# Moving the transposes of the attention's output between the two state products

### Which function is being tuned?

```python
latent = silu(rmsnorm(x, ln_w) @ w_comp)
q, k, v = split(latent @ w_qkv)             # 12 heads of 16
q_f, k_f = elu(rope(rmsnorm(q))) + 1, elu(rope(rmsnorm(k))) + 1
kv_input = einsum('blhd,blhe->blhde', k_f, v) * gate * dt
kv_states = cumsum(kv_input / (df + 1e-8), axis=1) * df
z_states = cumsum(k_f * dt / (df + 1e-8), axis=1) * df
out = einsum('blhd,blhde->blhe', q_f, kv_states) / clip(sum(q_f * z_states), 1e-5)
x = x + rmsnorm(out, memn_w) @ w_proj * silu(latent @ w_outgate)
return x + silu(rmsnorm(x) @ w1) * (rmsnorm(x) @ w2) @ w3
```

### What was edited?

In TensorE's list of a period, the products of the first state, `a.state(0)`, stand ahead of the wait for `h2_done` and of the transposes `b.att_t()`, and the products of the second, `a.state(1)`, behind them. No instruction is added or taken away, and no other engine's list changes.

```diff
                 if a:
                     a.scores(1)
+                if a:
+                    a.state(0)
                 if b:
                     if t:
                         t.wait(h2_done)
                     b.att_t()
                 if a:
-                    a.state(0)
                     a.state(1)
                 if b:
                     b.project()
```

### Where does the old version spend its time?

One profiled execution on the slowest core, in us unless ns is written; L12 is line 12 of the kernel. 1 busy time (PEld: TensorE's weight loads), 2 busy tenths in 40 slices (PEclk: granted clock), 3 DMA queues, 4 the chain that ended last, 5 costly groups with the idle time before them and its releaser, 6 DMA issues. The chain is left out here.

```text
span 2088.5 us, 46697 instructions
## 1 busy us (share of the span) xinstructions
PE 1906.6 (91%) x15392; PEld 1649.6 (79%) x15392; DVE 1344.0 (64%) x4451; ACT 1156.4 (55%) x2670; POOL 761.4 (36%) x702
## 2 busy tenths in 40 slices
PE   3899479999999999999999999972999999999997
PEld 3897267777777777777777777752999999999997
DVE  4222458988889898989898989842444444444442
ACT  2554346666666666666676766622545454454542
POOL 4100011343434343444444444431344443444444
PEclk9999759999999999999999999985999999999999
DMA  9862300111111111111111111115778878787884
GB/s 249 161 132 60 75 9 18 30 33 29 33 29 33 29 33 29 33 29 33 29 33 29 33 29 33 34 30 152 175 185 183 190 176 194 173 195 178 187 186 91
DMA packets 211702, 187.47 MB, mean 90 GB/s; under 512 B 52532, under 2 KB 192792, under 8 KB 211544
## 3 DMA queue, kind: packets, MB, share of 16 engines
q1 hardware_dynamic: 179480, 157.11, 28.3%
q0 software_dynamic: 32112, 29.23, 9.7%
HBM read 140.31 MB, written 48.09 MB: 90 GB/s over the span
## 5 line engine op out<-in xcount | busy, mean ns | idle before, releaser
L1633 POOL DMA_INDIRECT out<-task_out,task_ids x159 | 266.5, 1676 | 390.8 <-DVE task_out L1566 334.9
L1675 PE MATMUL psum<-task_w,task_hidden 128*128 128x192 f32 x1908 | 318.9, 326 | 0.5 <-DVE task_out L1564 0.5
L1675 PEld LDWEIGHTS psum<-task_w,task_hidden 128*128 128x128 f32 x1908 | 308.9, 190 | 0.8 <-issue 0.8
L1176 POOL DMA_INDIRECT dispatched<-rows,dest x192 | 220.0, 1146 | 106.7 <-issue 55.2
L1342 PE MATMUL psum<-back_t,w 96*128 96x273 f32 x1024 | 249.3, 396 | 2.5 <-ACT back_t L1039 2.5
L1342 PEld LDWEIGHTS psum<-back_t,w 96*128 96x128 f32 x1024 | 194.6, 191 | 52.3 <-ACT qk L995 7.9
L1592 ACT ACTIVATE task_w_hi<-task_w 128x768 fp32r<-128x768 f32 x106 | 83.8, 838 | 258.0 <-DMA task_b<-expert_b 258.0
L1602 ACT ACTIVATE task_hidden<-psum,task_b 128x384 f32<-128x384 f32 x318 | 182.2, 580 | 78.9 <-PE psum L1664 77.8
L1139 POOL TENSOR_TENSOR v_ext<-v,gate_tmp 91x576 f32<-91x576 f32 x32 | 37.3, 1165 | 406.1 <-DVE gate_tmp L710 406.1
L1564 DVE TENSOR_TENSOR task_out<-psum,task_b 128x192 f32<-128x192 f32 x159 | 56.8, 358 | 147.2 <-PE psum L1675 147.2
L352 PE MATMUL psum<-w_class,pixels_t 128*128 128x192 f32 (+1 forms) x840 | 140.6, 334 | 11.9 <-DVE pixels_t L255 11.9
(11 more groups left out here) (217 smaller groups left out, 4506.5 us busy)
## 6 DMA issues: line engine op xcount, KB each, us to landing
task_w<-in_ffn_w SPq DMA_DIRECT2D x53, 576.0 KB, 4.3
task_w<-in_ffn_w SPq DMA_DIRECT2D x53, 384.0 KB, 4.5
task_w<-in_ffn_w SPq DMA_DIRECT2D x106, 192.0 KB, 4.5
pixels<-in_x SPq DMA_DIRECT2D x28, 672.0 KB, 12.1
task_rows<-dispatched SPq DMA_DIRECT2D x53, 288.0 KB, 3.4
h<-tokens SPq DMA_DIRECT2D x34, 204.8 KB
h_again<-tokens SPq DMA_DIRECT2D x34, 204.8 KB
out<-h SPq DMA_DIRECT2D x32, 204.8 KB
```

The lines of the kernel that those rows point to most:

```text
L1176: PO.indirect_dma_start(out=mem.xs, out_offset=bass.IndirectOffsetOnAxis(ap=di[:, t.lane, q, j:j + 1], axis=0), in_=row[:, t.lane, j, q, : ...
L1633: nc.gpsimd.indirect_dma_start(out=out, out_offset=bass.IndirectOffsetOnAxis(ap=ids[:, u % 4, q:q + 1], axis=0), in_=ys[:, p, q, :], in_of ...
L1675: last = MM(DOWN[q % 2][:, 0:D], hid[:, p, m, q * 128:(q + 1) * 128], w2[:, p, m, :], start=(m == 0), stop=(m == NM - 1))
```

### How fast was the old version?

| what | value |
|---|---|
| median of three runs | 2089.86 us |
| profiled execution, its own time | 2090.61 us |
| its span | 2088.5 us |
| granted TensorE clock, mean | 0.961 |
| TensorE busy | 1906.6 us (91%) |
| VectorE busy | 1344.0 us (64%) |
| ScalarE busy | 1156.4 us (55%) |
| GpSimd busy | 761.4 us (36%) |
| TensorE in 300 to 1340 us | 1012.47 us busy, clock 0.99 |

### What happened to the run time?

Run time went up by 1.0%.

The changed kernel takes 2110.07 us, the median of three runs (2108.85, 2110.07 and 2121.71), against 2089.86 before: a ratio of 1.0105 with a 95% interval of 1.0057 to 1.0153. It is slower, by about 20 us. The highest of the three runs also had the lowest mean granted clock, 0.952 against 0.957 and 0.958; it has no profile, so where it lost another 11.6 us is not shown.

The account below looks back on a forecast made before the run. The prediction took TensorE to bound the stage between 230 and 1,340 us. A mean of 0.43 us over 29 periods, +12.5 us with nothing given back, on 2089.86 us gave 2102.0 us, between 2095.0 and 2107.0.

Parts of the forecast that it names:

- The steady term: TensorE idles until v_ext: stretch starts +0.61 and +0.25 us later in alternating periods, mean 0.43, +12.5 us over 29.
- Nothing gave it back: TensorE's other waits are small or at the edges, VectorE's chain moves along, the transposes' copy stays covered.
- the sum over the edges: Whole stage: only the 29 periods waiting for h2 counted, +12.5 us; other waits called small or only at the edges.
- the other side: If v_ext arrives by the second scores' issue, first state fills h2's wait, 29 times 0.69 us: about 2,070 us; faster 0.07.
- premise that TensorE bounds this stage: Between 230 and 1,340 us TensorE has little idle time; its recurring wait is for h2, 29 times, 19.9 us.

### Why the prediction had the right cause and too small a sum

The main cause of the loss is that TensorE now waits for `v_ext`, the weighted values that GpSimd makes, with nothing in hand. The first state's products need `v_ext`, which GpSimd ended at 837.30 us in one period of the changed kernel, when VectorE had completed `h2`, which the transposes need, at 836.69. Before, the transposes filled the time until `v_ext` came; after, they stand behind the products that wait for it. Between 230 and 1,360 us TensorE waited 20.4 us for `h2` and 0.5 us for `v_ext` before, and 34.5 us for `v_ext` after. With the old order and only this wait added, the kernel took 2107.66 us, 18.85 us above the kernel before in runs beside it, where the change took 20.2 us more: the wait makes nearly the whole loss, and the order little or none. About 12.5 us of the loss is the wait in every period, and 7.9 us is TensorE's clock, which the wait kept at half for longer in one early period.

- **The steady term was right.** The forecast put the first state's start behind `v_ext`, at +0.61 and +0.25 us in two kinds of period, a mean of 0.43 and 12.5 us over 29 periods. Measured between the starts of `v_ext` in the two traces: +0.50 and +0.35 us in turn, the mean again 0.43, and 12.46 us over 29 periods. The misses of 0.1 us in the two kinds cancel, so that the mean came out so exactly is in part luck.
- **Nothing gave it back, as forecast.** The loop runs through TensorE's products and VectorE's list to the next `v_ext`, so every later start moved along. The copy of the transposes stayed hidden: it ended at 839.41 us, and the projection began at 839.96.
- **The step that failed was the sum over the edges, which had no term for the clock.** The forecast counted the 29 periods with a wait for `h2` and put the others at nothing. In the first period in which a sequence reaches the back, the stage of the transposes, the clock is still at half, 1.2 GHz. Before, TensorE went from the second scores to the transposes without a gap, and the clock was full from about 312 us on. The change puts 0.50 us of idle there, and the clock stayed at half until about 328 us: one period grew from 36.30 to 44.18 us, +7.88 us. Together with 12.46 and a difference of 0.05 in the period ahead this is the 20.39 us that the sequences grew by; 2089.86 + 12.5 + 7.9 = 2110.3 us, and 2110.07 were measured. The forecast of 2102.0 us, with 2107.0 as its upper end, lacked the second term.
- **That the idle time holds back the clock was tried by itself.** With the wait for `v_ext` added in that one period and the old order everywhere, ten runs of ten took 2095.65 to 2100.89 us. With the new order in that one period, and an operand that is ready early in place of `v_ext`, twelve of twelve took 2085.19 to 2091.39. It is a strong tendency, not a law: an execution with the old order in that period, and the change in the 30 periods behind it, also had the late rise, with a period of 42.63 us, and four of 21 runs of the kernel before (median 2089.64 us), none of them profiled, took 2094.54 to 2097.65 us. Why the clock rises late without the idle stays open.
- **The price of the other side was wrong too.** The forecast said that without the wait for `v_ext` the first state would fill the wait for `h2` and bring 20 us. With the key features in place of `v_ext` the two waits vanished, but periods at full clock lasted 34.78 and 34.45 us, just as before. TensorE then waited 21.6 us for VectorE's masks of the third scores. VectorE's list was the next limit, with next to no time to spare, and the forecast's premise that TensorE bounds this stage held only in part. Worse, this wait lies between short products, and the clock fell behind it in 14 periods: 2164.59 us.

The Trainium skill, on the page "TensorE: Matmul & The Clock Gate", section "Part 1: The HAM clock gate", says that half rate is the state of rest and that activity releases it, with a timing that varies between runs. The trace agrees: in both kernels the clock was 0.50 behind the idle stretches at the start of the sequences and rose during uninterrupted work, at about 312 and 328 us. The page also puts the cost of the ramp at less than 1% of a typical kernel's span; here the later rise alone cost 7.88 us of 2,090, 0.4%, and that is more than a third of the change's loss.

### What carries over to other kernels?

When an instruction is moved ahead of a wait to fill it, look up when its own operands arrive: here it came 0.25 to 0.6 us after the awaited one, and a gap that other work had filled became an empty one. Count the first periods apart from the loop, and ask there where TensorE's clock is still at half: a gap of 0.5 us was worth 8 us, sixteen times its length. A wait of 0.7 us in the loop need not be worth 0.7 us: see which engine would be waited for next. Here, with the wait filled, TensorE waited 21.6 us for VectorE's masks instead, and the period at full clock was no shorter.

### What did the runs show of the hardware that was not expected?

- An idle time of 0.50 us in TensorE's work, at a clock of 0.50 and between products, delayed the rise to full clock by about 16 us; without it the rise came near 312 us in the kernel before and near 311 with the new order alone, but with the change in all later periods alone it came near 327, without that idle.
- In the kernel with the key features in place of `v_ext` in every period, waits of 0.67 to 0.90 us at full clock, between short products of the attention's values, were followed by a fall to half in 14 periods, each 4.6 to 6.3 us longer for it; others of the same length were not. From 909 us on it was every fourth period (those that start at 909.02, 1052.25, 1195.45 and 1338.68 us), and then the one behind the last of these. The clock came back some 10 to 14 us after the fall, ahead of the long feed-forward products. The waits of 0.53 to 0.88 us ahead of the transposes in the kernel before brought no such fall in its profile, and those of 1.0 to 1.3 us for `v_ext` in the loop brought one fall in one profiled execution of three. So it is not the length of a wait alone that decides; what else does was not tried.
